# An expert loop run unit by unit, with six PSUM banks for the loop's products

### What is the reference?

```python
# layers 0, 2, 3
h1 = jnp.einsum('bsd,edh->bseh', x, w1)
h2 = jnp.einsum('bsd,edh->bseh', x, w2)
hidden = jax.nn.silu(h1) * h2
expert_out = jnp.einsum('bseh,eho->bseo', hidden, w3)
return jnp.einsum('bseo,bse->bso', expert_out, dispatch)
...
# layer 1: for each expert
h = jax.nn.gelu(xf @ w1 + bb1, approximate=False)
y = h @ w2 + bb2
return (acc + we[:, None] * y, None)
```

### What does the change do?

TensorE's loop takes one unit at a time: its up products, the down product of the unit three before it (four in the GELU layer), its spread. The banks are dealt anew. In the SiLU layers h1 has bank 0 alone, h2 banks 2 and 3, the spread bank 4 alone; in the GELU layer h1 has banks 0 and 2 and the spread 3 and 4. The sums have 6 and 7 in the first half of a layer and 1 and 5 in the second, and TensorE's wait on X in the middle is gone. ScalarE takes `activate` of a unit and then `round_hidden` of the unit before. VectorE takes gate and weigh of one unit, with the gates of the first two units ahead; the four steps of the first half's `residual` stand in four units in place of one pair.

```diff
--- before.py
+++ after.py
@@ -45,8 +45,7 @@
 GBASE = [sum(GATED[:n]) for n in range(5)]
 PARTS = [e // PART for e in EXPERTS]
 PBASE = [sum(PARTS[:n]) for n in range(5)]
-PLAG = 2
-LAG = 2 * PLAG
+LAG = (3, 4, 3, 3)
 NB = 4
 BODY = 8
 WARM = (14, 6, 8, 14)
@@ -392,59 +391,61 @@
         def ffn_tensor(pe, l):
 
 
-            E, base, pairs = EXPERTS[l], UBASE[l], UNITS[l] // 2
-            gelu = l == GELU_LAYER
-            def quarter(half, p):
-                return 2 * half + p // E
-            def product(p, k):
-                e, read = p % E, S("gated") if k else S("act_done")
-                before = GBASE[l] if k else base
-                cols = [slice(half * HALF + p // E * CH, half * HALF + (p // E + 1) * CH) for half in range(2)]
-                for half in range(2):
-                    if p:
-                        pe.wait_ge(read, before + 2 * p + half - 1)
-                    nc.tensor.matmul(ps[:, 2 * k + half, :], w_hi[:, e, k, :], x2[:, cols[half]], start=True, stop=False)
-                for half in range(2):
-                    nc.tensor.matmul(ps[:, 2 * k + half, :], w_lo[:, e, k, :], x2[:, cols[half]],
-                                     start=False, stop=True).then_inc(S("h2_done") if k else S("h1_done"), 1)
-            def products(p):
-                product(p, 0)
+            E, base, U = EXPERTS[l], UBASE[l], UNITS[l]
+            gelu, lag = l == GELU_LAYER, LAG[l]
+            def place(u):
+                return u % 2, u // 2 % E, u // 2 // E
+            def product(u, k):
+                half, e, g = place(u)
+                cols = slice(half * HALF + g * CH, half * HALF + (g + 1) * CH)
+                bank = second_bank(l, u) if k else first_bank(l, u)
+                if k:
+                    if u >= 2:
+                        pe.wait_ge(S("gated"), GBASE[l] + u - 1)
+                elif gelu:
+                    if u >= 2:
+                        pe.wait_ge(S("act_done"), base + u - 1)
+                elif u:
+                    pe.wait_ge(S("act_done"), base + u)
+                nc.tensor.matmul(ps[:, bank, :], w_hi[:, e, k, :], x2[:, cols], start=True, stop=False)
+                nc.tensor.matmul(ps[:, bank, :], w_lo[:, e, k, :], x2[:, cols], start=False, stop=True)\
+                    .then_inc(S("h2_done") if k else S("h1_done"), 1)
+            def products(u):
+                product(u, 0)
                 if not gelu:
-                    product(p, 1)
-            def spread(p):
-                for half in range(2):
-                    if p:
-                        pe.wait_ge(S("hid_done"), base + 2 * p + half - 1)
-                    nc.tensor.matmul(ps[:, 4 + half, :], picked(quarter(half, p), p % E), dispT[:],
-                                     start=True, stop=True).then_inc(S("db_done"), 1)
-            def down(p):
-                e, g = p % E, p // E
-                for half in range(2):
-                    u = 2 * p + half
-                    if e == 0 and g == 1:
-                        pe.wait_ge(S("x_updated"), xdone(2 * l + 1) + half + 1)
-                    if gelu and e == 0:
-                        q = quarter(half, p)
-                        rows = slice(32 * q, 32 * q + 32)
-                        nc.tensor.matmul(ps[:, 6 + half, :], b2hl[rows].rearrange("p a c -> p (a c)"), dispT[rows, :],
-                                         start=True, stop=False, tile_position=(rows.start, 0))
-                    pe.wait_ge(S("hid_lo"), base + u + 1)
-                    for part in (hid_hi, hid_lo):
-                        mm = nc.tensor.matmul(ps[:, 6 + half, :], dn[:, e], part[:, u % NB, :],
-                                              start=(e == 0 and part is hid_hi and not gelu),
-                                              stop=(e == E - 1 and part is hid_lo))
-                    mm.then_inc(S("w3_done"), 1)
+                    product(u, 1)
+            def spread(u):
+                half, e, g = place(u)
+                if gelu:
+                    if u >= 2:
+                        pe.wait_ge(S("hid_done"), base + u - 1)
+                elif u:
+                    pe.wait_ge(S("hid_done"), base + u)
+                nc.tensor.matmul(ps[:, spread_bank(l, u), :], picked(2 * half + g, e), dispT[:], start=True, stop=True)\
+                    .then_inc(S("db_done"), 1)
+            def down(u):
+                half, e, g = place(u)
+                bank = sum_bank(g, half)
+                if gelu and e == 0:
+                    q = 2 * half + g
+                    rows = slice(32 * q, 32 * q + 32)
+                    nc.tensor.matmul(ps[:, bank, :], b2hl[rows].rearrange("p a c -> p (a c)"), dispT[rows, :],
+                                     start=True, stop=False, tile_position=(rows.start, 0))
+                pe.wait_ge(S("hid_lo"), base + u + 1)
+                for part in (hid_hi, hid_lo):
+                    mm = nc.tensor.matmul(ps[:, bank, :], dn[:, e], part[:, u % NB, :],
+                                          start=(e == 0 and part is hid_hi and not gelu),
+                                          stop=(e == E - 1 and part is hid_lo))
+                mm.then_inc(S("w3_done"), 1)
 
             if gelu:
                 nc.tensor.transpose(ps[:, 4, 0:E], b1n[:], ident[0:E, 0:E]).then_inc(S("b1_turned"), 1)
@@ -468,6 +469,7 @@
                 binary_turn(pe)
             pe.wait_ge(S("x2_lo"), 4 * l + 2)
             products(0)
+            products(1)
 
             keep_warm(WARM[l], WARM_BANK[l])
             pe.wait_ge(S("disp_done"), l + 1)
@@ -483,15 +485,31 @@
             if l == 2:
                 pe.wait_ge(S("wb_hi"), 1)
             spread(0)
-            for p in range(1, pairs + PLAG):
-                if p == E:
+            for u in range(1, U + lag):
+                if u == U // 2:
                     pe.wait_ge(S("x2_lo"), 4 * l + 4)
-                if p < pairs:
-                    products(p)
-                if p >= PLAG:
-                    down(p - PLAG)
-                if p < pairs:
-                    spread(p)
+                if 2 <= u < U:
+                    products(u)
+                if u >= lag:
+                    down(u - lag)
+                if u < U:
+                    spread(u)
+        def first_bank(l, c):
+            return 2 * (c % 2) if l == GELU_LAYER else 0
+        def second_bank(l, c):
+            return 2 + c % 2
+        def spread_bank(l, c):
+            return 4 - c % 2 if l == GELU_LAYER else 4
+        def sum_bank(g, half):
+            return (6 + half, (1, 5)[half])[g]
 
         def ffn_scalar(act, l):
             base, U, gelu = UBASE[l], UNITS[l], l == GELU_LAYER
@@ -527,10 +545,10 @@
                     act.wait_ge(S("gated"), at + (GBASE[l] + c - 1))
                 if gelu:
                     e = (at + c) // 2 % EXPERTS[l]
-                    nc.scalar.activation(gated[:, c % NB, :], ps[:, c % 2, :], ACT.Gelu, bias=b1T[:, e:e + 1])\
+                    nc.scalar.activation(gated[:, c % NB, :], ps[:, first_bank(l, c), :], ACT.Gelu, bias=b1T[:, e:e + 1])\
                         .then_inc(S("act_done"), 1)
                 else:
-                    nc.scalar.activation(act_s[:, c % 2, :], ps[:, c % 2, :], ACT.Silu).then_inc(S("act_done"), 1)
+                    nc.scalar.activation(act_s[:, c % 2, :], ps[:, first_bank(l, c), :], ACT.Silu).then_inc(S("act_done"), 1)
 
             def round_hidden(at, c):
 
@@ -539,30 +557,28 @@
                     act.wait_ge(S("w3_done"), at + (base + c - NB + 1))
                 nc.scalar.activation(hid_hi[:, c % NB, :], hid[:, c % NB, :], ACT.Copy).then_inc(S("hid_hi"), 1)
 
-            def pair(at, c):
-                for half in range(2):
-                    activate(at, c + half)
-                if not (isinstance(at, int) and at + c < 2):
-                    for half in range(2):
-                        round_hidden(at, c - 2 + half)
-            pair(0, 0)
+            def unit(at, c):
+                activate(at, c)
+                round_hidden(at, c - 1)
+            activate(0, 0)
+            activate(0, 1)
             act.wait_ge(S("disp_turned"), l + 1)
             nc.scalar.activation(dispT[:], ps[:, 4, :], ACT.Copy).then_inc(S("dispT_done"), 1)
-            for c in range(2, BODY, 2):
-                pair(0, c)
+            round_hidden(0, 0)
+            for c in range(2, BODY):
+                unit(0, c)
             if gelu:
 
                 for at in range(BODY, U, BODY):
-                    for c in range(0, BODY, 2):
-                        pair(at, c)
+                    for c in range(BODY):
+                        unit(at, c)
             else:
                 with nc.scalar.Fori(BODY, U, BODY) as at:
-                    for c in range(0, BODY, 2):
-                        pair(at, c)
-            for c in range(2):
-                round_hidden(U, c - 2)
+                    for c in range(BODY):
```

(56 more changed lines are left out.)

### What did one profiled run look like?

How to read it: one execution, slowest core, us unless ns; L and a number is a source line. 1 busy time by engine, 2 the same in 40 slices (tenths; PEclk the granted TensorE clock), 3 DMA queues, 4 the chain that set the end, 5 groups by cost and what they waited for, 6 DMA issues and landing times. The chain is left out here.

```text
span 771.1 us, 10907 instructions
## 1 busy us (share of the span) xinstructions
PE 693.6 (90%) x3116; PEld 514.9 (67%) x3116; DVE 506.4 (66%) x923; ACT 428.5 (56%) x812; POOL 368.5 (48%) x351
## 2 busy tenths in 40 slices
PE   7899999988999998289788877889999989999996
PEld 5477765656788786266565545668878767788784
DVE  4999998115877876230263545397787734877876
ACT  3653733235566665278467753466666635666663
POOL 4520003130677775112037761237777733577774
PEclk9799999999999999579789989999999989999999
DMA  2030003020000000201122003300000030000001
GB/s 38 2 70 0 1 1 69 0 42 1 0 1 0 1 1 0 28 15 36 28 48 35 1 0 69 70 0 1 1 0 1 0 69 1 0 2 1 0 1 27
DMA packets 33644, 12.76 MB, mean 17 GB/s; under 512 B 18041, under 2 KB 33537, under 8 KB 33601
## 3 DMA queue, kind: packets, MB, share of 16 engines
q1 hardware_dynamic: 32721, 11.42, 8.2%
q10 hardware_dynamic: 880, 0.79, 0.5%
HBM read 9.65 MB, written 0.52 MB: 13 GB/s over the span
## 5 line engine op out<-in xcount | busy, mean ns | idle before, releaser
L575 POOL TENSOR_TENSOR hid_lo<-area,hid_hi 128x512 fp32r<-128x512 f32 x216 | 275.2, 1296 | 138.7 <-ACT hid_hi L540 138.5
L693 DVE TENSOR_TENSOR area<-ps,area 128x512 f32<-128x512 f32 x224 | 144.2, 685 | 32.1 <-PE ps L427 29.9
L533 ACT ACTIVATE area<-ps 128x512 f32<-128x512 f32 x192 | 104.4, 596 | 106.3 <-PE ps L414 106.3
L681 DVE TENSOR_TENSOR area<-ps,area 128x512 f32<-128x512 f32 x192 | 123.5, 685 | 57.0 <-PE ps L414 56.9
L540 ACT ACTIVATE hid_hi<-area 128x512 fp32r<-128x512 f32 x224 | 129.6, 632 | 7.8 <-DVE area L693 7.8
L414 PE MATMUL ps<-x,w_lo 128*128 128x512 f32 x416 | 133.4, 402 | 0.0
L411 PE MATMUL ps<-x,w_hi 128*128 128x512 f32 x416 | 133.3, 402 | 0.0
L1148 DVE SCALAR_TENSOR_TENSOR area<-area 128x256 f32<-128x256 f32 x236 | 109.6, 539 | 0.3
L444 PE MATMUL ps<-hid_hi,dn 128*128 128x512 f32 x224 | 94.0, 420 | 11.8 <-POOL hid_lo L575 10.5
L414 PEld LDWEIGHTS ps<-x,w_lo 128*128 128x128 f32 x416 | 79.7, 192 | 19.2
L411 PEld LDWEIGHTS ps<-x,w_hi 128*128 128x128 f32 x416 | 79.4, 192 | 18.9 <-ACT area L530 0.5
(11 more groups left out here) (290 smaller groups left out, 895.3 us busy)
## 6 DMA issues: line engine op xcount, KB each, us to landing
raw_up<-in_L_ffn_w SPq DMA_DIRECT2D x24, 256.0 KB, 4.9
raw_dn<-in_L_ffn_w SPq DMA_DIRECT2D x6, 256.0 KB, 5.8
raw_up<-in_L_ffn_W SPq DMA_DIRECT2D x2, 256.0 KB, 4.3
out<-X SPq DMA_DIRECT2D x2, 256.0 KB, 3.1
area<-area SPq DMA_DIRECT2D x1, 508.0 KB
area<-area SPq DMA_DIRECT2D x1, 448.0 KB
X<-in_x ACTq DMA_DIRECT2D x1, 256.0 KB, 4.0
X<-in_x SPq DMA_DIRECT2D x1, 256.0 KB, 4.9
```

The lines of the kernel that those rows point to most:

```text
L533: nc.scalar.activation(act_s[:, c % 2, :], ps[:, c % 2, :], ACT.Silu).then_inc(S("act_done"), 1)
L575: nc.gpsimd.tensor_tensor(hid_lo[:, c % NB, :], hid[:, c % NB, :], hid_hi[:, c % NB, :].bitcast(F32), ALU.subtract).then_inc(S("hid_lo"), 1)
L681: nc.vector.tensor_tensor(gated[:, c % NB, :], ps[:, 2 + c % 2, :], act_s[:, c % 2, :], ALU.mult)\
L693: nc.vector.tensor_tensor(hid[:, c % NB, :], ps[:, 4 + c % 2, :], gated[:, c % NB, :], ALU.mult)\
```

### How fast was the old version?

| | |
|---|---|
| time, median of 3 runs | 772.8 us (772.23 to 773.14) |
| profiled execution, time | 772.88 us |
| profiled execution, span | 771.1 us |
| TensorE (PE) busy | 693.6 us, 90% |
| VectorE (DVE) busy | 506.4 us, 66% |
| ScalarE (ACT) busy | 428.5 us, 56% |
| GpSimd (POOL) busy | 368.5 us, 48% |
| mean granted TensorE clock | 0.937 of full speed |

### Did it help?

The kernel now needs 1.5% more time.

The kernel became slower: 784.1 us median (780.97 to 786.88) against 772.5 us (771.21 to 773.14), a ratio of 1.0151 with a 95% interval of 1.0099 to 1.0204, some 11.6 us. The profiled execution took 781.57 us, span 779.8 us, 8.7 us over the span before. Runs of either kernel scatter by several us, so what follows leans on stages of the profiled executions, read from TensorE's timeline.

The account below looks back on a forecast made before the run. TensorE was taken to bound the SiLU loops; 772.8 us less 2.4 for three SiLU layers and 2.2 for the GELU layer gave about 768.2, set at 768.8 for anything missed, range 764 to 774.

Parts of the forecast that it names:

- The start of a SiLU layer: Start of each SiLU layer: the single spread bank makes the second spread wait for the first weighing, about 0.3 us lost.
- The steady loop: SiLU loops: TensorE-bound at 1.63 us a unit, no matmul removed; single banks hold with 0.28 us left, nothing gained.
- The case that the prediction feared: SiLU loops: single banks of h1 and spread don't hold, every unit slips 0.05 us, about 778 us; chance of slower 0.17.
- The middle: Middle of each SiLU layer: residual pair and the next lose about 1.3 us; spreading the adds gains 0.4 us.
- The end: End of each SiLU layer: down products three units behind and no pairing bring back 0.7 us before the layer norm.
- The GELU layer: GELU layer: some 7 us of the low-part waits lie there; single units gain a third, 2.2 us.

### Why was the prediction wrong?

It forecast a faster kernel, 768.8 us with 764 to 774 as the range, and the kernel became slower and took 784.1. The main cause is the start of the three SiLU layers, which lost 14.9 us.

- **The start of a SiLU layer: the step that failed.** The prediction counted only the second spread's wait for the first weighing there and put 0.3 us a layer on it (it measured 0.78). The change also moves unit 1's up products ahead of the warm-up matmuls with one h1 bank, and they wait for the activation of unit 0. ScalarE's program has that activation behind the router's exponential, and the trace shows it in that order, at 191.58 behind 190.05 us. So TensorE idled 4.87 us in layer 0 and then ran the warm-ups, meant to fill the router's time, when the router was already done. The three starts, from the first up product to the first spread, took 14.24, 11.90 and 13.95 us in place of 8.60, 8.03 and 8.60: 14.9 us, and the main cause of the loss. With the warm-ups moved ahead of the waiting products, and nothing else changed, the starts took 8.61, 8.09 and 8.61 us and the kernel 773.5. With two banks each for h1 and the spread in the first half of a SiLU layer, which takes the wait away, they took 8.61, 8.04 and 8.60 and the kernel 765.3.
- **The clock made it dearer.** In layer 0 the 14 warm-ups took 5.21 us behind the idle stretch, 3.33 before the change, at granted clocks averaging 0.62 and 1.00. The Trainium skill says in "TensorE: Matmul & The Clock Gate", Part 1, that the throttled clock is the default and that activity releases it, with levels of 1.2 and 2.4 GHz; the trace agrees, with matmuls of 512 columns 0.43 us apart right after the idle time, against 0.232 in the loops, and a granted clock of 1.00 again from the first spread on. In "PSUM — Partial Sum Buffer", "Engine vs sequencer instructions", it says that matmuls start in program order; here too the trace agrees, as no warm-up started before the waiting product at 192.23 us.
- **The steady loop: held, not quite.** The prediction found 0.28 us of slack with single banks and expected nothing lost. In layer 2, in the run with two banks each in the first half, steady stretches of eight units took 13.01 us there and 13.17 in the second half with single banks: 0.02 us a unit, some 3.8 us over 192 units (an estimate from those two numbers). The case that the prediction feared, 0.05 us a unit as the reason for a slower kernel, was the right kind of cost and less than half its size, and it was not what decided.
- **The middle: sign wrong.** Spreading the residual over four units was to gain 0.4 us a layer. Before, two pairs took 3.87 and 3.94 us in place of 3.25, 1.3 us lost. After, the eight units around it took 14.57 to 14.69 us, 1.6 more than the 13.01 of eight units with two banks and some 1.5 more than the 13.17 with single ones. VectorE's work stayed the same, and four units are too few to hide it: a unit of 1.63 us leaves VectorE some 0.26 us beside the gate and the weighing (an estimate from 685 ns for each of them), one add takes 0.68, and VectorE was busy for 5.98 of 6.13 us there. Whether the single spread bank adds to this was not tested.
- **The end: right sign, half the size.** About 0.4 us gained in layer 2, where 0.7 was predicted.
- **The GELU layer: right direction, a fifth of the size.** It was priced by a third of the wait on the low part, 2.2 us, and went from 54.33 to 43.53 us in the profiled executions, 10.8. The wait was not the measure of it. Before, TensorE's spreads in the first half came 2.6 and 3.8 us apart in turn, 6.4 us for four units, and by its timeline a round trip set that: spread, weighing, two activations ahead of the rounding, low part, down product, next spread. After, steady units follow at 1.16 us, which is five matmuls at 0.232. That the round trip is the limit is read from the timeline; no run changed it alone. With that layer alone changed the kernel took 765.0 us, 0.9908 of the time before, 7.2 us less by the medians. That this gain was larger than predicted made the whole miss smaller; that was luck.

Together: 14.9 + 5.1 - 10.8 = 9.2 us in the profiled executions, 11.6 in the medians. What makes up the other 2.4 us was not isolated. In two other profiles of this GELU loop the layer took 46.8 and 46.9 us and so gained 7.4 to 7.6, which would make the sum some 12.5 (an estimate from these numbers); so that layer alone can hold the difference.

### What carries over to other kernels?

When a loop's first iterations are pulled ahead of filler work, look at what each of them waits for at the start, in the queue of the engine that must release it: a wait that has slack in the steady state can stand behind a long serial stage there, and everything queued after it, warm-ups first, moves with it. A buffer that fits by the steady sum still needs its price at the first turn. Extra work on an engine is hidden only by as many units as it takes to fit into the time that each of them leaves that engine. For a loop that by its timeline is bound by a round trip between engines, price a finer interleave by the period that the busiest engine allows and not by the waits that the profile lists.

### What was not expected of the hardware?

The granted clock fell towards the end of a stretch of 4.87 us without a matmul, 0.89 on average over it, and the 14 matmuls behind it took 1.88 us more than before the change. The same GELU loop took 43.5 and 43.6 us in two profiled executions and 46.8 and 46.9 in two others; its first stretch had a granted clock of 0.72 over 9 us in the changed kernel, where the stage took 43.5, and of 0.50 over some 11 us in the two longer ones. Why it stayed low for longer there is not known.
